# A two-layer attention and feed-forward kernel: one pool of six PSUM banks, rounding steps and masks on other engines, values projected with the keys

## The chip, the cores and the metric

One Trainium2 chip, all eight of its cores. The metric is the device time in microseconds of the slowest core, so a delay that hits one core alone counts in full. Each batch of two is shared by four cores; every core computes the first layer for all 2048 tokens of its batch and the second layer's queries for 512 tokens of its own.

## The reference, cut to what matters

The input `x` is [2, 2048, 256]. Four residual blocks follow one another:

```
x = x + latent_attention(layernorm(x))   # 8 heads of 128, keys and values from 2 latent groups of 32
x = x + ffn(layernorm(x))                # 256 -> 704 -> 256, weights and activations in blockwise FP4
x = x + rotary_attention(layernorm(x))   # 16 heads of 16, one key/value head, biases, rotary embedding
x = x + ffn(layernorm(x))
# attention: softmax(mask(q k^T) * scale) v, causal; scores in float32
# FP4, along the last dimension in blocks of 16:
scale = max(max|block| / 6, 1e-12); q = GRID[searchsorted(MID, |x / scale|)] * sign(x) * scale
GRID = 0, 0.5, 1, 1.5, 2, 3, 4, 6
h = silu(xq @ wq_gate.T) * (xq @ wq_up.T); ffn = fp4(h) @ fp4(w_down).T
```

## The kernel before, in words

The work is two phases that overlap at their border. The **latent** phase normalizes four chunks of 512 tokens, turns them (`turn_x`), projects keys, queries and values (`key` L1203 to L1211, `query` L1192 to L1202, `value` L1213), copies them by DMA into stacks (`latent_q_stack`, `latent_k_stack`), and then works through eight units (two key/value groups times four chunks, in the order 0, 1, 3, 2). The **own** phase runs the feed-forward tiles of 128 tokens (16 of the first feed-forward, 4 of the second), and the rotary attention in four units.

A unit has two passes over the same product. In the first, each `piece` (L1223 to L1232) is a matmul of 128 query rows by up to 512 keys, and VectorE reduces it to a maximum per row (`read`, L1560 to L1570). A piece on the diagonal is masked: in the latent phase one VectorE custom instruction adds a mask (`future_q`) to the piece in PSUM and takes the maximum (L1569, followed by a short read-out of its accumulator); pieces off the diagonal use a plain reduce (L1565). The row maxima are turned by TensorE (`turn`, L1239), split in two by VectorE and sent by two DMAs on SyncE's queue (`load_max`, L1138) into two extra rows of the query stack. In the second pass `scores` (L1261 to L1283) multiplies keys by queries with these rows included, so that ScalarE can take the exponent at once (`exp`, L1419). On the diagonal a second matmul of 128 columns adds a mask (L1281). `values` (L1302) and `sums` (L1325) multiply the probabilities; GpSimd adds pairs of probability tiles beforehand (L1504).

**PSUM.** Eight banks: three slots (`ps_slot0` to `2`) for pieces, turned tiles and products; three for scores (`ps_scores0` to `2`), filled in strict rotation, so that score n waits for the exponent of score n - 3; one for the output, one for the sums. The sums bank becomes a fourth slot in the own phase once the latent sums are kept. While no scores of the phase are under way, projections may use score banks as well (`open_banks`, L215).

**FP4 rounding.** For an activation tile (`quant_x`, 256 columns; `quant_h`, 704 columns) and for each of 12 parts of the weights (`round`, 352 columns) there are eight steps on VectorE: block maximum, scale, reciprocal, multiply, then the exponent bits of each element (an integer AND, L2389 and L1619), a maximum and a multiply by a constant (L2391 and L1621), and an addition and a subtraction (L2393, L2395, L1623) that round to the grid. In `quant_h` step 5 is already on ScalarE (L2161).

**What sets the order.** A planner (`Plan.run`, L260) simulates the engines with a cost in ns for each job and writes one fixed order for each engine; the banks are chosen there too. A table `LEAN` adds a bonus or malus to kinds of jobs. Each engine then executes its list in order. `keep_warm` (L323) inserts extra matmuls (L857, `ps_slot<-ident`, 128x512, they compute nothing that is used) where the plan shows TensorE waiting for long. SyncE's queue carries the input loads, the query stacks (L1129), the feed-forward weights (`load_feed_forward`, L993: L995 and L996, 1408 and 704 KB) and the row maxima (L1138). GpSimd's queue carries the key stacks, ScalarE's only the copies of the first chunk's stacks.

## Time and profile before

| what | us |
|---|---|
| three timed runs | 691.38, 697.14, 695.82 |
| their median | 695.82 |
| the profiled execution | 696.22 |
| span of its slowest core (core 4), first to last instruction | 694.4 |
| spans of the other seven cores | 681.2 to 684.9 |
| TensorE busy on core 4 | 673.9 (97%) |
| VectorE busy | 564.5 (81%) |
| ScalarE busy | 378.2 (54%) |
| GpSimd busy | 277.7 (40%) |

The profiled execution is 1.8 us longer than the span of its slowest core; that is what lies around the span. A matmul's busy time includes the filling and draining of the array, so 97% doesn't mean that columns stream for 97% of the time: short waits hide in it, and they show as idle time of the weight load (PEld), which for most matmuls has to follow the same semaphore. The granted clock of TensorE stands in the windows as a share of full speed: 1.00 is 2.4 GHz, 0.50 is 1.2 GHz.

### The profile page before, as it was taken

The page shows a single profiled execution, that of the slowest core. Times are in us where ns is not written, and L with a number is a line of the kernel's source. Part 1 is how long each engine was busy: PE and PEld are TensorE (multiplying, and loading weights), DVE is VectorE, ACT ScalarE, POOL GpSimd, SP SyncE. Part 2 cuts the span into 40 slices and gives each one's busy share as a digit, 9 for nine tenths or more (in the row PEclk, how much of TensorE's full clock was granted, in tenths as well). Part 3 has the DMA queues.
Part 4 walks back from the last instruction along what each step waited for, and adds up shares of the span by engine and source line. Part 5 has one row for each costly group of instructions (what it writes and reads, how often), then busy time and mean ns, then how long its engine had stood idle before and what let it go on. Part 6 is the DMA issues. An engine that isn't in the chain of part 4 may idle for free.

```text
span 694.4 us, 13430 instructions; the slowest of 8 cores (681.2 to 694.4 us)
## 1 busy us (share of the span) xinstructions
PE 673.9 (97%) x4197; PEld 397.1 (57%) x4197; DVE 564.5 (81%) x1420; ACT 378.2 (54%) x773; POOL 277.7 (40%) x303
## 2 busy tenths in 40 slices
PE   8997999999999999999999999999999999999997
PEld 4564555555545545556566688786755343355675
DVE  2375699999988889888889999999998999736483
ACT  3441436451755756557977644553626646777731
POOL 5231007462876785775776453341332000001120
PEclk9997699999999999999999999999999999999999
DMA  8664022004000000000000031000010000000000
GB/s 237 151 142 145 2 62 57 10 3 108 17 2 2 1 17 2 2 17 2 2 17 1 1 67 25 2 1 1 1 32 2 1 1 1 1 2 1 1 17 15
DMA packets 20190, 20.38 MB, mean 29 GB/s; under 512 B 7034, under 2 KB 15228, under 8 KB 20092
## 3 DMA queue, kind: packets, MB, share of 16 engines
q1 hardware_dynamic: 18876, 17.17, 10.0%
q0 software_dynamic: 768, 1.57, 0.9%
q10 hardware_dynamic: 480, 0.79, 0.5%
q8 instruction: 38, 0.62, 0.4%
q14 instruction: 28, 0.23, 0.1%
HBM read 10.24 MB, written 0.59 MB: 16 GB/s over the span
## 4 chain that ended last, share of the span: by engine, by line
PE 80%; DVE 11%; issue 5%; ACT 3%; POOL 0%; POOLq 0%; ACTq 0%; DVEq 0%
PE ps_slot L1231 11%; PE ps_scores L1278 11%; PE ps_out L1302 8%; PE ps_slot L2008 6%; PE ps_out L1942 4%; PE ps_scores L1922 4%; PE ps_sums L1325 4%; PE ps_slot L1896 3%; PE ps_slot L2027 3%; PE ps_scores L2008 2%; PE ps_out L857 2%; DVE rotary_piece_max L2310 2%; PE ps_scores L2027 2%; PE ps_scores L1201 1%; PE ps_scores L1281 1%
## 5 line engine op out<-in xcount | busy, mean ns | idle before, releaser
L1419 ACT ACTIVATE probs<-ps_scores 128x512 f32<-128x512 f32 (+1 forms) x320 | 149.2, 542 | 103.7 <-issue 34.3
L1504 POOL TENSOR_TENSOR latent_both<-probs 128x512 f32<-128x512 f32 (+2 forms) x144 | 160.0, 1135 | 76.6 <-ACT probs L1419 56.9
L1565 DVE TENSOR_REDUCE latent_piece_max<-ps_slot 128x1 f32<-128x512 f32 x192 | 119.9, 680 | 14.2 <-PE ps_slot L1231 13.1
L1231 PE MATMUL ps_slot<-latent_k_stack,latent_q_stack 96*128 96x512 f32 (+3 forms) x320 | 122.8, 427 | 1.1 <-DVE latent_piece_max L1565 0.6
L1278 PE MATMUL ps_scores<-latent_q_stack,latent_k_stack 98*128 98x512 f32 (+1 forms) x320 | 116.6, 408 | 4.0 <-issue 3.6
L2066 ACT ACTIVATE probs<-ps_scores 128x512 f32<-128x512 f32 (+3 forms) x160 | 72.8, 552 | 29.9 <-PE ps_scores L1922 16.2
L1231 PEld LDWEIGHTS ps_slot<-latent_k_stack,latent_q_stack 96*128 96x128 f32 x320 | 59.4, 195 | 42.2 <-DVE latent_piece_max L1565 17.4
L1278 PEld LDWEIGHTS ps_scores<-latent_q_stack,latent_k_stack 98*128 98x128 f32 x320 | 62.3, 197 | 29.2 <-ACT probs L1419 18.1
L1569 DVE CUSTOM_DVE_ANT_0 ps_slot<-ps_slot,future_q 128x128 f32<-128x128 f32 (+3 forms) x128 | 59.9, 513 | 19.2 <-PE ps_slot L1231 18.9
L1302 PE MATMUL ps_out<-probs,latent_v_tiles 128*32 128x512 f32 (+3 forms) x640 | 68.1, 544 | 0.0
L2231 POOL TENSOR_TENSOR tile_rstd<-tile_spread,minus_half 128x1 f32<-128x1 f32 x20 | 13.2, 658 | 111.0 <-DVE tile_spread L2363 110.9
L2245 POOL TENSOR_TENSOR rotary_quantized<-rotary_h_work,rotary_h_scale 128x704 f32<-128x704 f32 x20 | 28.2, 1412 | 68.2 <-DVE rotary_h_work L2393 56.6
L1922 PE MATMUL ps_scores<-rotary_q_stack,rotary_k_stack 98*128 98x512 bf16 (+3 forms) x160 | 48.1, 349 | 0.4
L2310 DVE TENSOR_REDUCE rotary_piece_max<-ps_slot 128x1 f32<-128x512 f32 x72 | 45.5, 675 | 1.9 <-PE ps_slot L1896 1.8
L1896 PE MATMUL ps_slot<-rotary_k_stack,rotary_q_stack 96*128 96x512 bf16 x120 | 43.4, 386 | 2.3 <-DVE rotary_piece_max L2310 1.3
L2393 DVE SCALAR_TENSOR_TENSOR rotary_h_work<-rotary_h_bits,rotary_h_work 128x704 f32<-128x704 f32 x40 | 35.9, 896 | 2.2 <-ACT rotary_h_bits L2161 2.1
L2161 ACT ACTIVATE rotary_h_bits<-rotary_h_bits,lift 128x704 f32<-128x704 f32 x20 | 17.7, 886 | 34.3 <-DVE rotary_h_bits L2389 34.2
L2312 DVE CUSTOM_DVE_ANT_0 ps_slot<-ps_slot,future_own 128x512 f32<-128x512 f32 x48 | 32.8, 715 | 2.8 <-PE ps_slot L1896 2.7
L2027 PE MATMUL ps_slot<-w_down_T,rotary_hidden_T 128*128 128x256 f32 x144 | 33.4, 382 | 0.3 <-ACT rotary_hidden_T L2106 0.3
L1942 PE MATMUL ps_out<-probs,rotary_v_tiles 128*32 128x512 f32 (+3 forms) x320 | 33.4, 534 | 0.0
L1302 PEld LDWEIGHTS ps_out<-probs,latent_v_tiles 128*32 128x32 f32 x640 | 17.0, 110 | 28.4 <-issue 25.1
L1325 PE MATMUL ps_sums<-latent_both,ones 128*32 128x512 f32 (+2 forms) x288 | 32.9, 529 | 0.0
(286 smaller groups left out, 1237.9 us busy)
## 6 DMA issues: line engine op xcount, KB each, us to landing
latent_q_stack<-w_gate_up_T_high SPq DMA_DIRECT2D x28, 128.0 KB, 2.4
x_tok<-in_x SPq DMA_DIRECT2D x4, 512.0 KB, 10.1
latent_q_stack<-w_gate_up_T_low SPq DMA_DIRECT2D x14, 128.0 KB, 2.4
latent_inverse_all<-latent_inverse SPq DMA_DIRECT2D x28, 64.0 KB, 2.1
latent_k_stack<-latent_k_part POOLq DMA_DIRECT2D x24, 64.0 KB, 2.8
raw_gu<-in_w_gu SPq DMA_DIRECT2D x1, 1408.0 KB, 10.4
probs<-in_wqT_a SPq DMA_DIRECT2D x1, 1024.0 KB, 9.4
probs<-in_wo_a SPq DMA_DIRECT2D x1, 1024.0 KB, 11.0
```

Of the source, the lines that this page charges most:

```text
L1231: nc.tensor.matmul(out[:, 0:w], stacks.q[0:MROW, u % att.ring, row * P:(row + 1) * P], stacks.k[0:MROW, g % att.kv_groups, c * CH:c * CH + ...
L1278: last = nc.tensor.matmul(out[:, off:], stacks.k[:, g % att.kv_groups, n * P:(n + 1) * P], stacks.q[:, u % att.ring, bank * CH + off:(bank ...
L1302: last = nc.tensor.matmul(ps_o[32 * h:32 * h + 32, off:], stacks.v[:, n, vg:vg + 32], probs[:, s % att.probs_slots, h, off:], start=n == 0 ...
L1325: last = nc.tensor.matmul(ps_n[32 * h:32 * h + 32, off:], kept["ones"][:], both[:, added.index(pair) % SUM_BUFFERS, h, off:], start=n == 1 ...
L1419: nc.scalar.activation(probs[:, s % att.probs_slots, bank, off:], ps_s[number % SCORE_BANKS][:, off:], ACT.Exp, scale=att.scale).then_inc( ...
L1504: nc.gpsimd.tensor_tensor(both[:, a % SUM_BUFFERS, bank, off:], probs[:, 2 * pair % att.probs_slots, bank, off:], probs[:, (2 * pair + 1) ...
L1565: nc.vector.reduce_max(piece_max[:, u, row, c:c + 1], scored, AX_X).then_inc(slot_read, 1)
L1896: nc.tensor.matmul(out[:, 0:w], stacks.q[0:MROW, own_chunk, row * P:(row + 1) * P], stacks.k[0:MROW, 0, c * CH:c * CH + w], start=True, st ...
L1922: last = nc.tensor.matmul(out[:, :, off:], stacks.k[:, 0, n * P:(n + 1) * P], att.heads_of(stacks.q[:, units[u][1], bank * CH:(bank + 1) * ...
L1942: last = nc.tensor.matmul(att.heads_of(ps_o[32 * h:32 * h + 32, :], off), stacks.v[:, n, 0:32], att.heads_of(probs[:, s % att.probs_slots, ...
L2027: last = nc.tensor.matmul(out[:, 0:D], hidden_t[:, c, :], w_down[:, c, :], start=c == 0, stop=c == HB - 1)
L2066: nc.scalar.activation(att.heads_of(probs[:, s % att.probs_slots, bank], off), att.heads_of(ps_s[number % SCORE_BANKS][:], off), ACT.Exp, ...
```

## The change

Five things change, and with them every engine's order, since the planner is run anew with a new `LEAN` table.

1. **Banks.** The three slots and three score banks become one pool of six (`ps_bank0` to `5`). Pieces, turned tiles and products may use banks 0 to 3, scores banks 5 down to 2. A score no longer follows the exponent of three scores before; it takes the first bank that is free.
2. **Latent piece masks.** A diagonal piece gets a second matmul of 128 bf16 columns (L1207 of the new kernel) that adds `future_q`; VectorE then uses the plain reduce for all 320 pieces. 128 instructions of 128x128 are added on TensorE; 128 custom instructions and 128 accumulator read-outs become 128 reduces.
3. **Rounding.** The AND and the max-multiply disappear. ScalarE writes |x| times 2^22 as bf16 (`grain`), and two `scalar_tensor_tensor` on VectorE take the maximum with 1.5 * 2^22 and add or subtract. Seven steps instead of eight. On VectorE this removes one pass of 704 columns for each of 20 tiles, two of 256 for each of 20 tiles, and two of 352 for each of 12 weight parts. On ScalarE it adds one pass of 256 columns for each of 20 tiles and one of 352 for each of 12 parts; the pass of 704 columns is there before and after.
4. **Values.** `key` projects keys and values in one go (128 output rows instead of 64, same 512 columns). ScalarE copies the value half out (`keep_v`, 4 of 64x512), and `value` is 4 transposes of 128x64 a chunk instead of 8 matmuls.
5. **Weights load.** The two DMAs of the feed-forward weights move from SyncE's queue to ScalarE's.

The number of filler matmuls (128x512 on `ident16`) falls from 99 to 60.

```diff
-SCORE_BANKS = 3
-SLOTS = 3
+BANKS = 6
+SLOT_BANKS = 4
+SCORE_BANKS = 4
...
-    "latent": {"add": 8250, "from_piece": 14550, "keep": 15350, "piece": -2000, "query": 20000, "round": 1800, "stack": -17150, "sums": -1000, "turn": -5800, "turn_gu": 1000, "values": -8600},
+    "latent": {"add": 10600, "exp": 41850, "from_absorb": -8000, "piece": -250, "query": 13900, "scores": -500, "sums": 52550, "turn_gu": -15100, "turn_x": 100, "values": -8800},
...
-        found = list(range(SLOTS))
-        if phase == "own" and self.placed.get(("latent", "keep_sums")):
-            found.append(SUMS_BANK)
-        if key in self.early and not self.scoring[phase] and (phase == "latent" or self.scores_left["latent"] == 0):
-            found += range(SLOTS, SLOTS + SCORE_BANKS)
-        return found
+        if key[1] == "scores":
+            return list(range(BANKS - 1, BANKS - SCORE_BANKS - 1, -1))
+        found = [SUMS_BANK] if phase == "own" and self.placed.get(("latent", "keep_sums")) else []
+        alone = key in self.early and not self.scoring[phase] and (phase == "latent" or self.scores_left["latent"] == 0)
+        return found + list(range(BANKS if alone else SLOT_BANKS))
...
-            p.job("stack", "SP", ("load_weights",), 4500, lands=9000)
+            p.job("load_weights", "ACT", ("load_weights",), 1400, [("stack", c, len(att.pairs) - 1)], lands=11000)
...
-                last = nc.tensor.matmul(out[0:kv_rows, :], raw.kv_down[:, k, 0:kv_rows], xn_t[:, k, :], start=k == 0, stop=k == DC - 1)
+                last = nc.tensor.matmul(out[:], raw.kv_down[:, k, :], xn_t[:, k, :], start=k == 0, stop=k == DC - 1)
...
             for t in range(tiles):
-                for k in range(DC):
-                    last = nc.tensor.matmul(out[:, t * v_cols:(t + 1) * v_cols], xn_t[:, k, t * P:(t + 1) * P], raw.kv_down[:, k, kv_rows:],
-                                            start=k == 0, stop=k == DC - 1)
+                last = nc.tensor.transpose(out[:, t * v_cols:(t + 1) * v_cols], v_turned[kv_rows:, t * P:(t + 1) * P], ident[kv_rows:, kv_rows:])
...
-            nc.tensor.matmul(out[:, 0:w], stacks.q[0:MROW, u % att.ring, row * P:(row + 1) * P],
-                             stacks.k[0:MROW, g % att.kv_groups, c * CH:c * CH + w], start=True, stop=True).then_inc(slot_filled, 1)
+            last = nc.tensor.matmul(out[:, 0:w], stacks.q[0:MROW, u % att.ring, row * P:(row + 1) * P],
+                                    stacks.k[0:MROW, g % att.kv_groups, c * CH:c * CH + w], start=True, stop=not masked)
+            if masked:
+                pe.wait_ge(raw.masks_ready, 3)
+                last = nc.tensor.matmul(out[:, w - P:w], kept["ident16"][:], kept["future_q"][:], start=False, stop=True)
+            last.then_inc(slot_filled, 1)
...
-            wait(pe, probs_ready, number - SCORE_BANKS + 1)
...
+            out = free_slot(op)
...
+        def keep_v(c):
...
+            nc.scalar.activation(v_turned[kv_rows:, :], slot(("key", c))[kv_rows:, :], ACT.Copy).then_inc(values_kept, 1)
...
+            elif op[0] == "quant_x" and op[2] == 4:
+                act.wait_ge(x_step, STEPS * TILE_ORDER.index(op[1]) + 4)
+                nc.scalar.activation(x_grain[:], x_work[:], ACT.Abs, scale=GRAIN).then_inc(x_step, 1)
...
-            nc.vector.tensor_tensor_reduce(out=scored, in0=scored, in1=kept["future_q"][:, CH - w:CH], scale=1.0, scalar=3 * NEG,
-                                           op0=ALU.add, op1=ALU.max, accum_out=piece_max[:, u, row, c:c + 1]).then_inc(slot_read, 1)
+            nc.vector.reduce_max(piece_max[:, u, row, c:c + 1], slot(op[1:])[:, 0:w], AX_X).then_inc(slot_read, 1)
...
-            elif k == 4:
-                ins = nc.vector.tensor_scalar(bits[:].bitcast(I32), work[:].bitcast(I32), EXP_MASK, None, ALU.bitwise_and)
-            elif k == 5:
-                ins = nc.vector.tensor_scalar(bits[:], bits[:], 1.0, ROUND, ALU.max, ALU.mult)
             else:
-                ins = nc.vector.tensor_tensor(work[:], work[:], bits[:], ALU.add if k == 6 else ALU.subtract)
+                ins = nc.vector.scalar_tensor_tensor(work[:], grain[:], 1.5 * GRAIN, work[:], ALU.max, ALU.add if k == 5 else ALU.subtract)
```

How the orders move, at three places.

SyncE's queue around the first row maxima, before. L1129 sends query stacks, L995 and L996 load the weights, L1138 sends the first maxima, L1146 gathers sums.

```order
L1129 DMA latent_q_stack<-w_gate_up_T_low 32x2x512 x4
L1129 DMA latent_q_stack<-w_gate_up_T_high 32x2x512 x4
L995 DMA raw_gu<-in_w_gu 128x11x256
L996 DMA raw_down<-in_w_down 128x2x704
L1138 DMA latent_q_stack<-latent_max_part 1x16x128 x4
```

The same place now (L1105 sends the stacks, L1112 the maxima).

```order
L1105 DMA latent_q_stack<-w_gate_up_T_low 32x2x512 x4
L1105 DMA latent_q_stack<-w_gate_up_T_high 32x2x512 x4
L1112 DMA latent_q_stack<-latent_max_part 1x16x128 x4
L1120 DMA latent_sums_sq<-latent_sums 32x1x16 x4
L1112 DMA latent_q_stack<-latent_max_part 1x16x128 x2
```

The two weight loads no longer stand in front of the maxima on this queue. ScalarE's list at the last chunk's projection, before (L1345 normalizes, L1361 copies a turned chunk, L1385 copies queries, L1364 values, L1392 keys, L1419 is the first exponent):

```order
L1364 ACTIVATE latent_v_tiles<-ps_scores 128x256
L1361 ACTIVATE latent_out<-ps_scores 128x512 x2
L1392 ACTIVATE latent_k_part<-ps_scores 64x512
L1385 ACTIVATE w_gate_up_T_high<-ps_scores 128x512 x2
L1419 ACTIVATE probs<-ps_scores 128x512
```

The same place now (L1330 copies a turned chunk, L1333 values, L1377 is `keep_v`, L1361 copies keys, L1354 queries, L1397 is the first exponent):

```order
L1330 ACTIVATE latent_out<-ps_bank 128x512
L972 DMA raw_gu<-in_w_gu 128x11x256
L973 DMA raw_down<-in_w_down 128x2x704
L1330 ACTIVATE latent_out<-ps_bank 128x512
L1333 ACTIVATE latent_v_tiles<-ps_bank 128x256
L1377 ACTIVATE latent_v_turned<-ps_bank 64x512
L1361 ACTIVATE latent_k_part<-ps_bank 64x512
L1354 ACTIVATE w_gate_up_T_high<-ps_bank 128x512 x2
L1397 ACTIVATE probs<-ps_bank 128x512
```

The weight loads now stand between the two copies of the last turned chunk. TensorE's list where pieces of later units run between the first units' scores, before (L1231 is a piece, L857 a filler):

```order
L857 MATMUL ps_slot0<-ident16 128x512
L1231 MATMUL ps_slot0<-latent_k_stack,latent_q_stack 128x512
L857 MATMUL ps_slot2<-ident16 128x512
L1231 MATMUL ps_slot2<-latent_k_stack,latent_q_stack 128x128
L857 MATMUL ps_slot1<-ident16 128x512
L1231 MATMUL ps_slot1<-latent_k_stack,latent_q_stack 128x128
L857 MATMUL ps_slot0<-ident16 128x512
L1231 MATMUL ps_slot0<-latent_k_stack,latent_q_stack 128x128
```

A like place now, soon after the first `values` (L1203 is a piece, L1207 its mask, L1247 a score, L1250 the score's mask):

```order
L1203 MATMUL ps_bank2<-latent_k_stack,latent_q_stack 128x128
L1207 MATMUL ps_bank2<-future_q,ident16 128x128
L1203 MATMUL ps_bank3<-latent_k_stack,latent_q_stack 128x512
L1247 MATMUL ps_bank5<-latent_q_stack,latent_k_stack 128x256
L1250 MATMUL ps_bank5<-future_k,ident16 128x128
L1203 MATMUL ps_bank0<-latent_k_stack,latent_q_stack 128x512
L1203 MATMUL ps_bank1<-latent_k_stack,latent_q_stack 128x512
L1203 MATMUL ps_bank2<-latent_k_stack,latent_q_stack 128x512
```

No filler is left there, four banks rotate among the pieces, and each diagonal piece is a pair.

## Rows read from the trace of the kernel before

**Rows 1.** Cores: span of each and its mean granted TensorE clock.

```profile
core 4: 694.4 us, clock 0.983
core 7: 684.9 us, clock 0.995
```

**Rows 2.** Windows of core 4: busy (x) of PE PEld DVE ACT POOL, PEclk, DMA share, GB/s.

```profile
75.00:200.00 125.00, 123.89 (x793) 65.38 (x796) 114.89 (x286) 58.74 (x131) 60.84 (x58) 0.97 0.16 36
200.00:375.00 175.00, 174.23 (x1135) 100.54 (x1135) 150.68 (x351) 118.36 (x234) 123.47 (x116) 1.00 0.03 6
375.00:500.00 125.00, 123.06 (x747) 97.08 (x744) 120.00 (x322) 65.06 (x133) 50.44 (x60) 1.00 0.07 14
500.00:600.00 100.00, 96.92 (x577) 41.29 (x576) 89.88 (x201) 55.54 (x119) 9.98 (x15) 0.98 0.03 7
```

**Rows 3.** Waits of PEld (us, times, longest): 75:200, 200:375, 500:600, 600:695.

```profile
PEld ps_slot L1231 <- DVE latent_piece_max L1565: 12.7, 34, 0.8
...
PEld ps_scores L1278 <- ACT probs L1419: 15.5, 28, 0.8
...
PEld ps_slot L1896 <- DVE rotary_piece_max L2310: 11.8, 30, 1.4
...
PEld ps_scores L1922 <- ACT probs L2066: 8.6, 23, 0.8
```

**Rows 4.** DMA issues of 48 to 64 us, core 4; last column us to landing.

```profile
latent_k_stack<-latent_k_part POOLq DMA_DIRECT2D x7, 64.0 KB, 4.0
latent_q_stack<-latent_max_part SPq DMA_DIRECT2D x2, 8.0 KB, 10.1
```

**Rows 5.** Timeline of TensorE at the first score: core 4, then core 0.

```profile
62.38 0.77 PE L1278 MATMUL ps_scores<-latent_q_stack,latent_k_stack 98*128 98x512 f32 x1 [3.61 <-issue]
...
59.83 0.47 PE L1278 MATMUL ps_scores<-latent_q_stack,latent_k_stack 98*128 98x512 f32 x1 [1.66 <-DVE latent_piece_max L1569]
```

**Rows 6.** Window of core 4 just behind that wait, columns as in rows 2.

```profile
62.00:83.00 21.00, 20.62 (x86) 13.57 (x90) 12.72 (x34) 6.96 (x16) 0.78 (x1) 0.51 0.01 2
```

**Rows 7.** Timeline of TensorE, value projection of one chunk, core 4.

```profile
23.54 1.89 PE L1219 MATMUL ps_slot<-raw_kv_down,latent_out 128*128 128x64 f32 x16
```

**Rows 8.** Timeline of TensorE, core 0: masked scores back to back.

```profile
258.65 0.34 PE L1278 MATMUL ps_scores<-latent_q_stack,latent_k_stack 98*128 98x384 f32 x1
...
258.87 0.48 PE L1278 MATMUL ps_scores<-latent_q_stack,latent_k_stack 98*128 98x512 f32 x1
...
259.24 0.48 PE L1231 MATMUL ps_slot<-latent_k_stack,latent_q_stack 96*128 96x512 f32 x1
```

**Rows 9.** Chain that ended last: eighteen bare matmuls of 512 or 384 columns.

```profile
315.60 3.80 PE ps_slot L2008 x18
```

**Rows 10.** Groups of VectorE by form: busy, mean ns | idle before.

```profile
L1565 DVE TENSOR_REDUCE latent_piece_max<-ps_slot 128x1 f32<-128x512 f32 x192 | 119.9, 680 | 14.2 <-PE ps_slot L1231 13.1
...
L1569 DVE CUSTOM_DVE_ANT_0 ps_slot<-ps_slot,future_q 128x512 f32<-128x512 f32 x32 | 21.6, 713 | 5.8 <-PE ps_slot L1231 5.6
...
L2389 DVE TENSOR_SCALAR rotary_h_bits<-rotary_h_work 128x704 int32<-128x704 int32 x20 | 11.9, 597 | 0.0
...
L2389 DVE TENSOR_SCALAR rotary_x_bits<-rotary_x_work 128x256 int32<-128x256 int32 x20 | 6.8, 341 | 0.1
...
L2391 DVE TENSOR_SCALAR rotary_x_bits<-rotary_x_bits 128x256 f32<-128x256 f32 x20 | 6.6, 331 | 0.1
...
L1619 DVE TENSOR_SCALAR latent_round_bits<-latent_round_work 128x352 int32<-128x352 int32 x12 | 5.1, 427 | 0.2
...
L1621 DVE TENSOR_SCALAR latent_round_bits<-latent_round_bits 128x352 f32<-128x352 f32 x12 | 4.6, 384 | 0.3
```

**Rows 11.** Group of ScalarE by form, columns as in rows 10.

```profile
L2156 ACT ACTIVATE rotary_x_source<-x_tok,tile_shift,tile_rstd 128x256 f32<-128x256 f32 x16 | 9.5, 596 | 6.0 <-DVE rotary_x_work L2395 5.0 <-PE ps_slot L1231 0.5 <-DVE tile_shift L2368 0.5
```

**Rows 12.** Windows of L2389 alone (count of rounding steps by stretch).

```profile
200.00:375.00 175.00, 6.32 (x10) 1.00 0.03 6
375.00:500.00 125.00, 8.71 (x22) 1.00 0.07 14
```

229 lines of the change are left out of this document (95 added, 134 removed).

## The prediction

> **What bounds the kernel now.** I read the cores first. The slowest, core 4, spans 694.4 us at a mean clock of 0.983; the next, core 7, spans 684.9 [rows 1]. The metric is the slowest core, so some 9.5 us belong to something that one core has and the others don't. The other numbers I read on core 4, by stretch.
>
> Then the windows [rows 2]. VectorE is at 114.89 of 125 us from 75 to 200, 150.68 of 175 from 200 to 375, 120.00 of 125 from 375 to 500 and 89.88 of 100 from 500 to 600. TensorE shows as all but full everywhere, but this hides short waits. So third come the waits of the weight load [rows 3]: from 75 to 200 it waits 12.7 us for VectorE to empty a piece's slot (diagonal pieces not counted), from 200 to 375 15.5 us for an exponent to empty a score bank (28 times, 0.8 us at most), from 500 to 600 11.8 us for VectorE again, from 600 on 8.6 us for exponents. The kernel is therefore bound by two engines in turn: TensorE waits briefly and often for VectorE, in the middle for ScalarE, although ScalarE is busy for only 118.36 of 175 us there. That is a shortage of banks and of order, not of ScalarE.
>
> Last I asked what core 4 has alone. Its first score starts at 62.38 us after 3.61 us of idle time, core 0's at 59.83 after 1.66 [rows 5]; right behind it TensorE's clock is granted at 0.51 for 21 us [rows 6], the lower of its two levels. The first score needs the first row maxima. Their two DMAs of 8 KB on SyncE's queue took 10.1 us to land, while key stacks of 64 KB from GpSimd's queue took 4.0 in the same stretch [rows 4]. In front of the maxima on SyncE's queue stand the 2.1 MB of feed-forward weights.
>
> **The change part by part.** The sum is made against the profiled execution, 696.2 us, which is 0.4 above the median of 695.8; the 1.8 us around the span stay.
>
> *Weights on ScalarE's queue.* The maxima are now first on their queue, and the new order puts the weight loads behind the first copy of the last turned chunk, about when the maxima go out. If a queue's own backlog made them late, they land well before TensorE has finished the pieces and projections ahead of the first score. On every core the idle time there goes (1.66 to 3.61 us), and core 4 keeps its clock. The likeliest slowest core is then one like core 7: 694.4 - 684.9 = 9.5, plus the wait of the ordinary core, of which I count 1.0 because the new order has only two pieces between the next turn and the scores. Term: **-10.5** (bounds 0 and -13). ScalarE has to issue two DMAs between two copies; the second turned half, and behind it keys and queries of the last chunk, can be late by that, covered by 16 pieces of the second unit.
> The row shows only that one queue was slow and another not. The Trainium skill (DMA: Bandwidth & Descriptors, "Queues, rings and completion order") says that SyncE and ScalarE each own a ring on the same 16 DMA engines, that descriptors of a ring are taken in order, and that an engine alternates between rings by packets. By it, small maxima on their own ring no longer stand behind the weights, and the term holds; if only the total traffic counted, they would land as late as before and the term would be near 0.
>
> *Values with keys.* A chunk's value projection is 16 records in 1.89 us [rows 7], 0.12 each; 4 transposes are 4 records, 0.47. Four chunks: 5.7 us less on TensorE. The key projection streams the same 512 columns. Two of the four stood where TensorE fills time or waits for inputs, and masks of 32 pieces are added in the same stretch. Term: **-1** (0 to -5). The four new copies on ScalarE (`keep_v`) are in front of the key copies; ScalarE waits in that stretch for TensorE anyway.
>
> *Masks on TensorE.* No row shows a masked piece; the masked score is the same pair. A masked score of 384 columns takes 258.87 - 258.65 = 0.22 us, of 512 columns 259.24 - 258.87 = 0.37 [rows 8]. Eighteen bare matmuls (twelve of 512, six of 384 columns) take 3.80 us [rows 9], so 0.23 and 0.17 each. The mask costs 0.05 or 0.14. I take 0.07, nearer the cheap case since three quarters of the diagonal pieces are shorter than 512: 128 x 0.07 = 9 us (6 to 18). Where TensorE waits for VectorE (75 to 200) half of it falls into waits. Term: **+4** (0 to +12).
>
> *Work that leaves VectorE.* Rounding [rows 10]: a tile loses 0.597 + 0.341 + 0.331 = 1.27 us, a weight part 0.427 + 0.384 = 0.81. Masks: 713 against 680 ns, 0.03 us for each of 128, about 4 us in all; the read-outs lie beside the next instruction. The remaining two passes have the size of the old ones. By stretch:
> - 75 to 200: five weight parts (4.1) and some 55 masks (1.8) make 5.9 us less of 114.9, against 12.7 us of waits for it. Term **-5**.
> - 200 to 375: seven parts (5.7), 38 masks (1.2) and five tiles (ten of L2389, two a tile [rows 12]) (6.3) make 13 us less; above all a fourth bank is open to scores where TensorE waited 15.5 us for three. A wait of 0.5 us hides some 0.2 us of a matmul that still runs. I take a third of the 15.5. Term **-6** (0 to -13).
> - 375 to 500: eleven tiles [rows 12], 14 us less of 120.0. TensorE has little to give: products and projections fill it (PEld 97.08 of 125, the highest of all stretches). Term **-4** (0 to -10).
> - 500 to 600: no tile is rounded here and rotary pieces keep their VectorE mask. Banks alone help little when VectorE paces. Term **-1** (0 to -4).
> - 600 on: waits of 8.6 us for exponents; a bank more. Term **-2** (+1 to -4).
>
> *Rounding on ScalarE.* The 704-column step is there before and after. New are 20 of 256 columns and 12 of 352. The price of one lies between the 341 ns of the VectorE step it replaces and the 596 ns of a 256-column pass with scale and bias [rows 10, 11]; I take 0.5, so 16 us in all. ScalarE has 57 us free between 200 and 375 and 60 between 375 and 500 [rows 2]. Each adds two crossings to a tile's chain, while it takes two VectorE steps out; counted as 0, hidden by other tiles and pieces on VectorE. Without that cover it is +0.2 us a tile, +4.
>
> *Fillers.* 39 fewer; they only fill idle time, 0 in the sum (see the rival).
>
> Sum: -10.5 - 1 + 4 - 5 - 6 - 4 - 1 - 2 = -25.5; 696.2 - 25.5 = 670.7, so **671 us**.
>
> **Rivals.**
> *A, the maxima are still late.* The weights share the DMA engines with everything, and on a core whose ScalarE is early they may even go out first. For it: the windows' traffic is near its peak behind that moment. Against: the key stacks' 4.0 us beside 10.1. Without the first term: 696.2 - 15 = **681**.
> *B, relief is hidden.* TensorE is the chain nearly everywhere; if the waits only move (a bank is free, but the probabilities or the maxima are next), only the first term and TensorE's own balance stay: 696.2 - 10.5 - 5.7 + 9 = **689**. Against it: the waits named in rows 3 end with exactly the resources that are widened.
> *C, slower: the clock.* Among the pieces, where TensorE waits for VectorE, the fillers are gone. If TensorE falls to its lower clock there for 21 us as in rows 6, it does some 10 us of work in them, so one such fall costs up to 10 us; the 9.5 us of rows 1 say the same. Two more of them on one core, with the first one still there and half the stretch terms (15 / 2 = 8): 696.2 + 20 - 8 = **708**. It decides from the second fall of one core on. For it: core 4 fell after a single wait of 3.61 us. The Trainium skill (TensorE: Matmul & The Clock Gate, "HAM oscillation — how this bites in real kernels") tells that gaps between bursts of matmuls bring the clock down again and again; by it, a kernel with fewer fillers pays at each pause, which is this rival. Against: fewer pauses and 128 more matmuls in the same stretches.
> *D, deeper.* With four banks on each side and VectorE lighter, most of the waits of rows 3 go: twice the stretch terms, **658**.
>
> **How the numbers follow.** Forecast 0.52, D 0.13, A 0.12, B 0.15, C 0.08. The range runs from D to just above B: 658 to 691; outside lie C and the tails of D. A measurement of this kernel tells about 1% from no change, here 688.9 to 702.8. Faster by over 1%: forecast, D, A and nearly half of B, 0.83; within 1%: the rest of B and the edge of C, 0.10; slower: 0.07.
>
> **What would show it.** First score: the maxima land within some 4 us, TensorE has no wait over 1 us before it, and no core has 20 us at the lower clock there; spans of the eight cores lie within 4 us. TensorE: waits for exponents between 200 and 375 fall from 15.5 to under 10, a masked piece starts its successor 0.04 to 0.14 us later. VectorE: busy time over the span falls by 35 to 45 us. ScalarE's rises by about 18. I am wrong on the first term if the maxima still take 8 us or more, or if another core falls; on the stretches if the waits of PEld carry other names with the same sum; in the sign if the lower clock holds for over 40 us of the slowest core.

## The result and the profile after

The changed kernel takes 673.16 us, the median of four timed runs, beside 696.48 for the kernel before on the same chip. The ratio is 0.967, with a 95% interval of 0.960 to 0.974. The forecast was 671 us with a range of 658 to 691. The profiled execution took 673.39 us, against 696.22 before, so there are 22.8 us to explain. In one of the four runs (703.37 us), and in some of the later kernels, the cores of one die or both show a lower granted clock than in the other runs, whatever the kernel; the times given count such runs unless it is said, the ratios and their intervals leave them out.

The view of the cores comes first, as before:

```profile
core 0: 670.1 us, clock 0.989
core 1: 666.7 us, clock 0.997
core 2: 668.5 us, clock 0.995
core 3: 670.1 us, clock 0.989
core 4: 669.0 us, clock 0.992
core 5: 671.6 us, clock 0.989
core 6: 670.3 us, clock 0.989
core 7: 668.9 us, clock 0.992
```

The cores now lie within 4.9 us instead of 13.2 (681.2 to 694.4). The fastest went from 681.2 to 666.7, which is 14.5; the distance between slowest and fastest gave 8.3 more. 14.5 + 8.3 = 22.8, the whole difference. Every core but one still shows 0.995 or less, and the spans follow the clock. The page of core 5 gives the engines' shares, then the chain that ended last:

```profile
PE 655.3 (98%) x4238; PEld 394.6 (59%) x4238; DVE 529.0 (79%) x1208; ACT 391.3 (58%) x807; POOL 278.7 (42%) x301
...
PE 77%; issue 15%; DVE 2%; DMA 2%; SPq 1%; ACT 1%; POOL 0%; POOLq 0%; ACTq 0%; DVEq 0%
```

VectorE lost 35.5 us (564.5 before), ScalarE gained 13.1 (378.2 before). In the windows of core 5, which answer to [rows 2], VectorE is down by 15.3 us between 200 and 375 and by 7.3 between 375 and 500, but not from 75 to 200, since more of the work now falls there (seven weight parts instead of five, 171 pieces instead of 168):

```profile
75.00:200.00 125.00, 124.83 (x872) 69.93 (x868) 114.81 (x227) 71.05 (x145) 71.73 (x66) 1.00 0.15 36
200.00:375.00 175.00, 175.00 (x1195) 108.05 (x1186) 135.36 (x295) 126.94 (x256) 122.41 (x116) 1.00 0.02 6
375.00:500.00 125.00, 123.61 (x739) 95.16 (x737) 112.69 (x292) 61.26 (x129) 46.41 (x54) 0.99 0.09 18
500.00:600.00 100.00, 97.70 (x634) 39.61 (x634) 87.60 (x204) 61.46 (x132) 5.61 (x12) 1.00 0.01 2
```

The waits of the weight load, in the order of [rows 3] (75:200, 200:375, 500:600, 600 on):

```profile
PEld ps_bank L1203 <- DVE latent_piece_max L1549: 2.1, 11, 0.3
...
PEld ps_bank L1247 <- ACT probs L1397: 7.0, 18, 0.8
...
PEld ps_bank L1871 <- DVE rotary_piece_max L2279: 8.6, 30, 0.8
...
PEld ps_bank L1889 <- ACT probs L2033: 5.8, 12, 0.8
```

So 12.7 became 2.1, 15.5 became 7.0, 11.8 became 8.6 and 8.6 became 5.8. Between 500 and 600 us, though, another wait grew by what this one lost. The waits for exponents there, before and after:

```profile
PEld ps_scores L1922 <- ACT probs L2066: 5.3, 12, 0.8
...
PEld ps_bank L1889 <- ACT probs L2033: 8.4, 24, 0.8
```

11.8 + 5.3 = 17.1 before, 8.6 + 8.4 = 17.0 after: in that stretch the waits only changed their name.

At the first maxima (DMA issues of core 5, 48 to 66 us) the 10.1 us of [rows 4] are gone:

```profile
raw_gu<-in_w_gu ACTq DMA_DIRECT2D x1, 1408.0 KB, 9.4
latent_k_stack<-latent_k_part POOLq DMA_DIRECT2D x12, 64.0 KB, 2.2
raw_down<-in_w_down ACTq DMA_DIRECT2D x1, 704.0 KB, 12.1
latent_q_stack<-latent_max_part SPq DMA_DIRECT2D x4, 8.0 KB, 2.3
```

TensorE has no idle time at the first score on any core. But something new stands in the timeline of core 5, ahead of the first piece, and a window just behind it has TensorE at the lower of its two levels (clock 0.50):

```profile
32.44 1.25 PE L834 MATMUL ps_out<-ident 128*128 128x512 bf16 x5
36.30 0.44 PE L1203 MATMUL ps_bank<-latent_k_stack,latent_q_stack 96*128 96x128 f32 x1 [2.61 <-issue]
```

```profile
36.20:46.20 10.00, 9.90 (x37) 7.20 (x37) 5.48 (x14) 3.23 (x6) 0.72 (x1) 0.50 0.65 151
490.20:493.40 3.20, 3.20 (x16) 0.48 (x16) 2.72 (x3) 0.45 (x1) 2.35 (x1) 0.50 0.01 4
```

Before the first piece five fillers run, then TensorE waits 2.61 us for the stacks, and the clock falls for 10.2 us. All eight cores show this, with falls of 3.4, 6.8 or 10.2 us, and six of them the second, short fall near 490 (3.4 us). I had not looked at this place. In the kernel before the wait of this stretch stood ahead of a key projection, at 30 to 34 us, behind eleven fillers; 1.1 to 1.4 us were left of it, and no core fell there.

### The profile page after: what moved, and what is told of

It reads as the page before. It is cut to its first block, busy times and chain, and to the rows that moved or that the text cites. A ratio compares the mean times of both kernels' runs of the same rounds, so it can differ in the third digit from the quotient of the medians.

```text
span 671.6 us, 13310 instructions; the slowest of 8 cores (666.7 to 671.6 us)
## 1 busy us (share of the span) xinstructions
PE 655.3 (98%) x4238; PEld 394.6 (59%) x4238; DVE 529.0 (79%) x1208; ACT 391.3 (58%) x807; POOL 278.7 (42%) x301
## 4 chain that ended last, share of the span: by engine, by line
PE 77%; issue 15%; DVE 2%; DMA 2%; SPq 1%; ACT 1%; POOL 0%; POOLq 0%; ACTq 0%; DVEq 0%
PE ps_bank L1203 12%; PE ps_bank L1247 12%; PE ps_out L1271 9%; PE ps_bank L1975 8%; PE ps_bank L1994 5%; PE ps_sums L1294 4%; PE ps_sums L1975 2%; DMA x_tok<-in_x 2%; PE ps_bank L1949 2%; PE ps_out L1909 2%; PE ps_sums L1994 2%; PE ps_bank L1175 2%; PE ps_bank L1889 1%; PE ps_bank L1207 1%; PE ps_bank L1250 1%
## 5 line engine op out<-in xcount | busy, mean ns | idle before, releaser
L1397 ACT ACTIVATE probs<-ps_bank 128x512 f32<-128x512 f32 (+1 forms) x320 | 153.2, 540 | 82.2 <-PE ps_bank L1247 22.7
L1549 DVE TENSOR_REDUCE latent_piece_max<-ps_bank 128x1 f32<-128x512 f32 (+3 forms) x320 | 172.6, 600 | 33.2 <-PE ps_bank L1207 19.4
L1203 PE MATMUL ps_bank<-latent_k_stack,latent_q_stack 96*128 96x512 f32 (+3 forms) x320 | 119.9, 422 | 2.6 <-issue 2.6
L1247 PE MATMUL ps_bank<-latent_q_stack,latent_k_stack 98*128 98x512 f32 (+1 forms) x320 | 118.0, 410 | 0.2
L2033 ACT ACTIVATE probs<-ps_bank 128x512 f32<-128x512 f32 (+3 forms) x160 | 74.2, 551 | 34.9 <-PE ps_bank L1893 16.9
L1203 PEld LDWEIGHTS ps_bank<-latent_k_stack,latent_q_stack 96*128 96x128 f32 x320 | 62.2, 198 | 26.6 <-issue 13.4
L1247 PEld LDWEIGHTS ps_bank<-latent_q_stack,latent_k_stack 98*128 98x128 f32 x320 | 60.2, 192 | 23.2 <-ACT probs L1397 12.2
L2200 POOL TENSOR_TENSOR tile_rstd<-tile_spread,minus_half 128x1 f32<-128x1 f32 x20 | 12.7, 633 | 110.6 <-DVE tile_spread L2332 110.5
L1889 PE MATMUL ps_bank<-rotary_q_stack,rotary_k_stack 98*128 98x512 bf16 (+3 forms) x160 | 47.6, 350 | 0.7 <-ACT probs L2033 0.3
L2279 DVE TENSOR_REDUCE rotary_piece_max<-ps_bank 128x1 f32<-128x512 f32 x73 | 45.5, 677 | 0.1
L1994 PE MATMUL ps_bank<-w_down_T,rotary_hidden_T 128*128 128x256 f32 x180 | 41.6, 380 | 0.1
L1207 PE MATMUL ps_bank<-future_q,ident 128*128 128x128 bf16 x128 | 30.2, 240 | 0.0
## 6 DMA issues: line engine op xcount, KB each, us to landing
x_tok<-in_x SPq DMA_DIRECT2D x4, 512.0 KB, 11.8
```

Of the source, the lines that this page charges most:

```text
L1203: last = nc.tensor.matmul(out[:, 0:w], stacks.q[0:MROW, u % att.ring, row * P:(row + 1) * P], stacks.k[0:MROW, g % att.kv_groups, c * CH:c ...
L1247: last = nc.tensor.matmul(out[:, off:], stacks.k[:, g % att.kv_groups, n * P:(n + 1) * P], stacks.q[:, u % att.ring, bank * CH + off:(bank ...
L1397: nc.scalar.activation(probs[:, s % att.probs_slots, bank, off:], slot(("scores", *op[1:]))[:, off:], ACT.Exp, scale=att.scale).then_inc(p ...
L1549: nc.vector.reduce_max(piece_max[:, u, row, c:c + 1], slot(op[1:])[:, 0:w], AX_X).then_inc(slot_read, 1)
L1889: last = nc.tensor.matmul(out[:, :, off:], stacks.k[:, 0, n * P:(n + 1) * P], att.heads_of(stacks.q[:, units[u][1], bank * CH:(bank + 1) * ...
L1994: last = nc.tensor.matmul(out[:, 0:D], hidden_t[:, c, :], w_down[:, c, :], start=c == 0, stop=c == HB - 1)
```

## The experiments

Each experiment ran beside runs of the kernel before, and ratios are to these; the 95% interval stands in brackets.

**The queue of the weights.** In the changed kernel this moves one call:

```
 ScalarE:  elif op[0] == "load_weights":
-              inputs.load_feed_forward(act)
+              return
 SyncE, behind the last stack of the second chunk:
+              inputs.load_feed_forward(sp)
```

> The changed kernel with one part undone: the 2.1 MB of feed-forward weights are issued from SyncE's queue again, behind the last query stack of the second chunk and so in front of the first row maxima; the order on all engines stays. Theory (the queue's own backlog delays the maxima): the first maxima take 8 to 10 us to land instead of 2.2, TensorE waits 1.5 to 4 us before the first score, where it waited for nothing, and the time rises by 2 to 4 us (675 to 677), by up to 10 (683) if a core falls to the lower clock behind that wait. Rival (only the total traffic counts): the maxima land as before, no wait, 673.

Measured: 674.17 us, ratio 0.969 (0.965 to 0.973), against 0.967: no difference that can be told. The maxima did land late, 5 to 8 us after their issue on all cores (core 5: issued at 50.2 and 50.8, landed at 57.2 and 58.3). Yet TensorE waits for nothing; in its timeline on core 5 the score follows a piece without a gap:

```profile
60.91 0.73 PE L1205 MATMUL ps_bank<-latent_k_stack,latent_q_stack 96*128 96x512 f32 x2
61.48 0.40 PE L1249 MATMUL ps_bank<-latent_q_stack,latent_k_stack 98*128 98x512 f32 x1
```

The maxima are late behind the weights, as the theory said, but in the new order nothing hangs on it. The part of the theory about time falls.

The opposite edit, this one part alone in the kernel before:

```
 ScalarE, behind the copy ("turn_x", 3, 0):
+    inputs.load_feed_forward(act)
```

> The kernel before with this one part alone: its feed-forward weights are issued from ScalarE's queue behind the first copy of the last turned chunk; nothing else moves. Theory: the first maxima land in under 4 us instead of 10.1, the idle time before the first score (1.66 to 3.61 us) goes, no core has 20 us at the lower clock there, and the slowest core is one of those with the short falls of before: 684 to 687 us in all instead of 696. Rival 1: the maxima are still late, 696. Rival 2: the wait goes but the clock of core 4 falls all the same, 693 to 695.

Measured: 691.97 us, ratio 0.995 (0.991 to 0.998): 4 us, not 10. Seven cores wait for nothing at the first score, but core 5 still does:

```profile
raw_gu<-in_w_gu ACTq DMA_DIRECT2D x1, 1408.0 KB, 10.2
raw_down<-in_w_down ACTq DMA_DIRECT2D x1, 704.0 KB, 13.4
latent_k_stack<-latent_k_part POOLq DMA_DIRECT2D x8, 64.0 KB, 4.6
latent_q_stack<-latent_max_part SPq DMA_DIRECT2D x2, 8.0 KB, 6.4
```

The 6.4 are the middle of two. The first maximum went out at 50.3, 0.2 us ahead of the first of the two weight loads, and landed after 1.8 us. The second went out at 50.9, 0.4 us behind that load of 1.4 MB (and 0.4 ahead of the one of 0.7 MB), and landed after 11.1, although the weights were on another queue. On the other cores the second took 5.5 to 8.1 us. Core 5 then waited 2.43 us and fell for 20.5 us. Three others (0, 2 and 7) had falls of 13.7 to 20.5 us near 502, where two cores of the kernel before had falls of 6.8; the edit touches nothing there, and why these are longer stays open. So here a small DMA is late when it is issued behind the large load, though on another queue. In the changed kernel both maxima start ahead of the weights, by 0.8 and 0.2 us. How little of a lead is too little, the run with the table of before shows below.

A second attempt issues the weights one copy later, so behind both maxima, and adds two fillers each at ("own", "key", 3) and the piece behind it, near 499 us:

```
-    if op[1:] == ("turn_x", 3, 0):
+    if op[1:] == ("turn_x", 3, 1):
         inputs.load_feed_forward(act)
+plan.warm["own", "key", 3] = 2
+plan.warm["own", "piece", 1, 13, 0, 512, False] = 2
```

> The kernel before with its weights on ScalarE's queue behind the second copy of the last turned chunk (so behind both first maxima; 0.2 us ahead of the second one, core 5 still waited 2.4 us and fell), and two fillers each on TensorE ahead of the key projection near 499 us and ahead of the piece behind it, where three cores of the last such run fell for 14 to 20 us. Theory (all that the slowest core has over the others is the lower clock at these two places): both maxima land in 2 to 3 us on every core, no core has 14 us or more at the lower clock, the slowest core spans 683 to 685 and the time is 685 to 687. Rival (falls come elsewhere instead, or the cores differ for another reason): 690 to 696.

Measured: 695.05 us, ratio 0.999 (0.997 to 1.000): a miss. Both maxima land in 1.9 to 3.5 us everywhere and nothing falls near 501, but the wait has moved to the next DMA in line. Key stacks take 7.0 us on core 5, against 4.2 on core 3, and the first piece that needs them waits:

```profile
69.15 0.79 PE L1233 MATMUL ps_slot<-latent_k_stack,latent_q_stack 96*128 96x512 f32 x1 [4.81 <-DVE latent_max_part L1593]
```

(The releaser named there had long been done.) Five cores waited 2.2 to 4.8 us there and fell for 10 to 17 us; the three that did not span 680.5 to 682.6. In the order of before, the 2.1 MB found someone who waits at each of the three places tried.

**The clock at the first pieces.** In the changed kernel:

```
 plan.keep_warm(WARM, 2600.0)
+plan.warm["latent", "piece", 0, 0, 0, 128, True] = 16
+plan.warm["own", "piece", 1, 0, 0, 512, False] = 3
```

> The changed kernel with more fillers on TensorE at two places: 16 instead of 5 before the first piece (where it waited 2.5 to 2.6 us for the stacks and every core's clock then fell for 3.4 to 10.2 us) and 3 before the first piece of the fifth own unit near 487 us (where it waited 0.64 us and most clocks fell for 3.4 us). Theory (these short pauses bring the clock down, and it costs up to half of the time at the lower level): no core has the lower clock between 34 and 60 us nor at 487 to 494, the first score starts 2 to 5 us earlier, and the time is 666 to 670. Rival (that stretch waits for copies and stacks and not for TensorE): the clock stays up but the time is 672 to 674. Rival 2 (the fillers themselves delay the pieces): 1 us slower.

Measured: 668.85 us (668.72 to 670.45), ratio 0.962 (0.960 to 0.965); its five runs lie below all those of the changed kernel (672.9 or more). The theory holds for both places together. The cores of the changed kernel tell them apart: core 2, with 6.8 us at the lower clock at the first pieces and no second fall, spans 668.5, and cores 4 and 7, with the same first fall and the second as well, span 669.0 and 668.9. So the second is worth some 0.4 us, and nearly all of the gain is the first. The timeline of core 5:

```profile
32.90 3.63 PE L836 MATMUL ps_out<-ident 128*128 128x512 bf16 x16
36.66 0.30 PE L1205 MATMUL ps_bank<-latent_k_stack,latent_q_stack 96*128 96x128 f32 x1
```

and its window over 34 to 48 us, now at full clock:

```profile
34.00:48.00 14.00, 13.87 (x69) 7.63 (x67) 10.30 (x30) 7.68 (x16) 4.81 (x10) 1.00 0.74 166
```

The eight cores span 664.6 to 666.9 us. The later experiments on the changed kernel stand on this one, since its cores hardly differ; those for which the planner makes a new order have the 16 fillers alone.

**The masks.** VectorE adds the mask again, with TensorE's second matmul gone:

```
-                                    stacks.k[...], start=True, stop=not masked)
-            if masked:
-                pe.wait_ge(raw.masks_ready, 3)
-                last = nc.tensor.matmul(out[:, w - P:w], kept["ident16"][:], kept["future_q"][:], start=False, stop=True)
+                                    stacks.k[...], start=True, stop=True)
 VectorE, for a masked piece:
+            nc.vector.tensor_tensor_reduce(out=scored, in0=scored, in1=kept["future_q"][:, CH - w:CH], scale=1.0, scalar=3 * NEG,
+                                           op0=ALU.add, op1=ALU.max, accum_out=piece_max[:, u, row, c:c + 1])
```

Without the added fillers:

> The changed kernel with one part undone: the masks of the 128 diagonal latent pieces are added by VectorE while it takes the maximum, as in the kernel before; no second matmul. Order and banks stay. Theory (the second matmul costs TensorE 0.07 to 0.13 us each and half of it falls on the path): TensorE is busy 9 to 15 us less, VectorE some 4 more, and the time falls by 2 to 6 us (667 to 671). Rival (VectorE paces this stretch and TensorE's addition is hidden): same or up to 3 us slower, 673 to 676.

Measured: 679.97 us, but each of its executions has two or more cores at a granted clock near 0.95; in the profiled one they are cores 6 and 7. The cores 0 to 5 span 662.1 to 665.1 us, against 666.7 to 671.6 in the changed kernel. With the added fillers:

> The kernel with more fillers (668.85 us) and, besides, the masks of the diagonal latent pieces on VectorE again (no second matmul). In the run without the added fillers the six cores of undisturbed clock spanned 662.1 to 665.1 us, against 666.7 to 671.6 with the masks on TensorE. Theory (the second matmul costs the path 4 to 5 us net): 664 to 665 us, better than both kernels. Rival (the lighter stretch of that run came from fewer microseconds at the lower clock, not from the masks): 667 to 669.

Measured: 665.7 us, the median of five of its six runs (664.63 to 669.60; the sixth, 752.07, has four cores at a clock of 0.81 to 0.85 and is left out), ratio 0.958 (0.955 to 0.960). The fastest and the slowest core:

```profile
core 3: 661.5 us, clock 1.000
...
core 6: 662.8 us, clock 0.997
```

The median of the eight is 661.75, against 665.0 for the kernel with more fillers: the masks on TensorE cost 3 us. The step was right in sign and near in size (+4). This version, about 30 us below the kernel before, is the best one measured.

**The values.** A chunk's values are 16 matmuls of 64 columns again, without the copy (`keep_v`):

```
-            pe.wait_ge(values_kept, op[1] + 1)
             for t in range(tiles):
-                last = nc.tensor.transpose(out[...], v_turned[...], ident[...])
+                for k in range(DC):
+                    last = nc.tensor.matmul(out[...], xn_t[:, k, t * P:(t + 1) * P], raw.kv_down[:, k, kv_rows:],
+                                            start=k == 0, stop=k == DC - 1)
```

> The kernel with more fillers (668.85 us) and values projected apart again (16 small matmuls a chunk instead of a copy and four transposes; no copy of the values on ScalarE), order and banks unchanged. Theory of the prediction (5.7 us less on TensorE, only 1 us of it on the path since these places wait for inputs): 669 to 671. Rival (this stretch is TensorE's own chain, so the 1.4 us of each chunk count): 672 to 675.

Measured: 675.39 us, ratio 0.970 (0.968 to 0.973). Seven cores span 669.4 to 670.2, with a median of 669.9, which is 4.9 more than with the values projected with the keys. The first score starts 3.6 us later (core 0: 62.0 against 58.4); the value projection of the fourth chunk comes behind it, near 82 us. The rival was right: nearly all of the 5.7 us stand on the path.

**VectorE's relief.** The absolute value as two passes on VectorE, in place of the one on ScalarE, for tiles and weight parts alike, and kept in f32 instead of bf16:

```
-    nc.scalar.activation(h_grain[:], h_work[:], ACT.Abs, scale=GRAIN)
+    nc.vector.tensor_scalar(grain.bitcast(I32), work.bitcast(I32), 0x7FFFFFFF, None, ALU.bitwise_and)
+    nc.vector.tensor_scalar(grain[:], grain[:], GRAIN, 0.0, ALU.mult, ALU.max)
```

> The kernel with more fillers (668.85 us), with the absolute value of the rounding taken on VectorE in two passes (bit mask, then product) instead of on ScalarE; order and banks stay, so VectorE carries about the load of the kernel before again, some 30 us more busy. Theory (the relief of VectorE is worth 8 to 10 us, what the terms for 75 to 500 us hold for the rounding): 676 to 680. Rival (the relief is hidden, banks and order carried the gain): 669 to 671.

Measured: 699.40 us, ratio 1.005 (1.003 to 1.007), so 30 us slower than with more fillers. VectorE is 44 us busier (572.7 against 528.8 on core 3), 9 more than core 3 of the kernel before, so this takes away more than the relief. A part of the 30 is clock: ahead of its last 3 us each core has 10 to 24 us at the lower level, which costs at most half of that; in the kernel with more fillers they have 3.4 at most. Then the planner was told, with the job moved to VectorE and its durations raised:

> The changed kernel with the absolute value on VectorE in two passes, where the planner knows of it and makes its own order; 16 fillers before the first piece. With the order kept it took 699 us. VectorE is busy some 44 us more than in the changed kernel and 9 more than in the kernel before. Theory (the relief is worth half of what VectorE's busy time changes where it paces, and the rest of the 30 was an order that didn't fit): 680 to 690. Rival (VectorE's load is hidden once the order fits): 669 to 675.

Measured: 699.48 us, ratio 1.005 (1.003 to 1.008). Neither theory nor rival: with this table, a new order does not give back anything.

**The banks.** The same order with a fourth bank less on each side; a routine walks through the order and deals each use the bank of its three that is free first by the plan (7 of the 1212 uses found none of theirs free and took another):

```
-SLOT_BANKS = 4
-SCORE_BANKS = 4
+deal(plan, slots=3, scores=3)
```

> The kernel with more fillers (668.85 us), with the same order of work on every engine but three banks dealt to pieces and tiles and three to scores instead of four and four that overlap (7 of 1212 uses take another bank, since none of the three was free there in this order). Theory (the fourth bank took away TensorE's waits for exponents between 200 and 375 us, 15.5 us of them before): the waits come back in part, 674 to 680. Rival (the order is what counts): 669 to 671.

Measured: 705.35 us, ratio 1.014 (1.012 to 1.016), 36 us slower. Waits of core 3 between 75 and 600 us:

```profile
PEld ps_bank L1240 <- DVE latent_piece_max L1586: 18.6, 63, 0.8
PEld ps_bank L1284 <- ACT probs L1434: 14.9, 35, 0.8
PEld ps_bank L1908 <- DVE rotary_piece_max L2316: 10.8, 33, 0.5
```

The waits of before are back in kind and size: core 3 of the kernel before has 17.7, 18.1 and 11.8 us of these three in the same window. But the time is higher than before by 9 us. The planner's own order for 3 and 3, with the changed table, does not help:

> The changed kernel with three banks for pieces and tiles and three for scores, where the planner makes its own order for them (with the changed table of leanings) instead of keeping the order for four and four; 16 fillers before the first piece as in the kernel with more fillers. With the order kept it took 705 us. Theory (a fourth bank is worth what the waits for exponents and pieces say, some 6 to 12 us, and the rest of the 36 was an order that didn't fit): 676 to 684. Rival (the banks themselves are worth more than the whole change): 695 or more.

Measured: 724.46 us, ratio 1.042 (1.038 to 1.045). Part of that is clock: its cores span 704.8 to 722.2, with 14 to 17 us at the lower clock near 58 us on four cores, and 17 more near 101 us on two of these. On core 1 (0.998) it is 704.8.

**The order.** Every edit is in, only the planner's table is that of before, so the order is new once more and not that of the kernel before:

```
 LEAN = {
-    "latent": {"add": 10600, "exp": 41850, ...},
-    "own": {"center": 22250, ...},
+    "latent": {"add": 8250, "from_piece": 14550, ...},
+    "own": {"down": -500, ...},
 }
```

> The changed kernel with every edit in it but the planner's table of leanings, which is that of the kernel before; 16 fillers before the first piece. Theory (the resources, banks and VectorE's relief, carry the gain and any order near it does): 672 to 678. Rival (the gain needs an order made for these resources; the kept orders of the last two runs, 30 and 36 us slower, point that way): 684 or more.

Measured: 697.77 us, ratio 1.005 (1.002 to 1.007). All five changes together, the masks' 3 us against them and the values' 5 for them, gain nothing with the table made for the kernel before. Two cores stay at 0.998, and even they span 686.5 and 688.6, where the kernel with more fillers has 665 and the two fastest of before have 681.2 and 681.9. The waits of core 0 between 75 and 600 us in this run, in the kernel with more fillers and in the kernel before:

```profile
PEld ps_bank L1248 <- ACT probs L1398: 19.2, 41, 0.8
PEld ps_bank L1204 <- DVE latent_piece_max L1550: 13.9, 31, 1.2
```

```profile
PEld ps_bank L1249 <- ACT probs L1399: 12.0, 39, 0.8
...
PEld ps_bank L1205 <- DVE latent_piece_max L1551: 4.0, 17, 0.8
```

```profile
PEld ps_scores L1278 <- ACT probs L1419: 18.1, 32, 0.8
PEld ps_slot L1231 <- DVE latent_piece_max L1565: 17.9, 45, 1.1
```

With four banks and a light VectorE, TensorE waits for exponents as long as before (19.2 and 18.1) and for pieces not much less (13.9 and 17.9). Even the wait ahead of the first score is back, 0.7 to 4.7 us on seven cores, with the weights on ScalarE's queue. Core 6, a timeline and the window behind it:

```profile
50.27 0.44 PE L1204 MATMUL ps_bank<-latent_k_stack,latent_q_stack 96*128 96x384 f32 x1
50.56 0.23 PE L1208 MATMUL ps_bank<-future_q,ident 128*128 128x128 bf16 x1
55.50 0.77 PE L1248 MATMUL ps_bank<-latent_q_stack,latent_k_stack 98*128 98x512 f32 x1 [4.71 <-issue]
```

```profile
52.20:62.00 9.80, 6.50 (x17) 3.45 (x18) 2.90 (x5) 1.68 (x3) 0.00 (x0) 0.50 0.52 148
```

TensorE was ready for the score at 50.8, 4.0 us after the first maximum was issued (46.8), and the second landed at 55.4. In the kernel before that stretch was 8.8 us (cores 0 and 4), in the changed one it is 11.3 (core 5). That stretch, which the order sets, decides whether late maxima are seen.

And the second maximum was late on seven cores although on all eight both maxima started ahead of both weight loads, the second by some 0.08 us. The issuing instructions take 0.4 to 1.3 us here, and it is their ends that sort the cores. On core 0 the second maximum's ended 0.07 us ahead of that of the 1.4 MB; it landed in 2.6 us, and this is the core without a wait. On the seven others it ended 0.02 to 0.75 us behind, and the maximum took 4.0 to 8.0 us. Core 6 (start and length of the issuing instructions; the first maximum takes 0.57 of the 1.90 us):

```profile
46.79 1.90 SPq L1113 DMA_DIRECT2D latent_q_stack<-latent_max_part  x2
...
47.48 0.46 ACTq L973 DMA_DIRECT2D raw_gu<-in_w_gu  x1
```

Over the twelve traces with the weights on ScalarE's queue, 144 of the 192 first maxima (two a core) ended their issue ahead of the 1.4 MB and landed in 1.8 to 5.0 us; 48 ended it behind and landed in 3.9 to 11.1. This is read from the traces; no run tests it by itself.

## Why the prediction held, and where it did not

The time was 673.2 for a forecast of 671, inside the range. That it came so near is luck in part: several of its steps were wrong or mis-sized, and two of these, fillers (4 us too low) and values (4 too high), offset each other.

*Weights on ScalarE's queue, -10.5.* Everything that was to be seen came: maxima in 2.2 us, no wait, no fall of 20 us there, spans near each other (4.9 us apart, 4 foretold). The distance between slowest and fastest core gave 8.3 of the 10.5. But the step that named the queue as the cause failed. With the queue alone the kernel before gains 4 us, and with the queue undone the changed kernel loses nothing. What holds is the order: there are 11.3 us between the first maximum and the first score instead of 8.8, and with the queue undone the second maximum was there at most 8.8 us after the issue of the first. The small weight that I gave to rival A (only the total traffic counts) was too small for the mechanism: issued behind 1.4 MB of the other queue, a DMA of 8 KB took 5 to 11 us. That agrees with the Trainium skill (DMA: Bandwidth & Descriptors, "Queues, rings and completion order") only in that the other queue's DMA was served at all before the weights were done (they landed at 60.7 and 64.7 on that core, the maximum at 62.0). The conclusion that I drew from it, that a ring of its own protects a small transfer, is the one that the run refutes.

*Fillers, 0.* Wrong, and it was rival C in small. Ahead of the wait of this stretch stand five fillers instead of eleven, the pause behind them is 2.3 to 2.6 us instead of 1.1 to 1.4, and it brought every core to the lower clock for 3.4 to 10.2 us, and this with the shorter fall near 490 cost 4 us (673.2 to 668.9). I looked for lost fillers among the pieces and not at the border ahead of them. The Trainium skill's warning (TensorE: Matmul & The Clock Gate, "HAM oscillation — how this bites in real kernels") about pauses between bursts was borne out here, already by a pause of 2.3 to 2.6 us, shorter than the waits in that section's example.

*Values with keys, -1.* The mechanism was right, the place was not: I held that two of the four chunks stood where TensorE waits. Measured: -4.9, close to its bound of -5. Three of the four chunks stand ahead of the first score, and that stretch is TensorE's own chain.

*Masks, +4.* Measured +3. The price of one was too low and the hidden part too small. A timeline of TensorE in the changed kernel, core 5:

```profile
46.85 0.48 PE L1203 MATMUL ps_bank<-latent_k_stack,latent_q_stack 96*128 96x512 f32 x1
47.17 0.23 PE L1207 MATMUL ps_bank<-future_q,ident 128*128 128x128 bf16 x1
47.21 0.48 PE L1203 MATMUL ps_bank<-latent_k_stack,latent_q_stack 96*128 96x512 f32 x1
```

A masked piece of 512 columns starts its successor after 0.36 us, a bare matmul of this size takes 0.23 [rows 9], so one mask is 0.13, near the upper of the two prices. At that price 128 of them would be 17 us, and 3 show; the price on shorter pieces was not read.

*Rounding on ScalarE, 0.* One pass took 0.42 us (256 columns) or 0.50 (352), for the 0.5 assumed. ScalarE's busy time rose by 13 for the 18 foretold, partly since the 704-column pass (L2131) takes 795 ns where the one before (L2161) took 886. No wait of TensorE names it.

*The relief of VectorE and the banks, -18 in five stretches.* What is left of the 14.5 us of the fastest core (which has a short fall in it), with masks and values at their measured sizes, is 14.5 + 3.3 - 4.9 = 12.9. The waits that I named did shrink as foretold (15.5 to 7.0 for "under 10"), except that those of 500 to 600 us only changed their name, and VectorE's busy time fell by 35.5 for 35 to 45. But the terms are no sum of prices of resources. Take either resource away in this order, and 30 or 36 us are lost, more than the whole change gains; keep both and give back the table, and 21 to 24 us are lost on cores of nearly full clock. The steps that took "a third of the 15.5" or set "5.9 us less" against a wait came near in size by luck. What was measured is that the gain belongs to resources and order together. The table alone is worth 29 us with all resources kept, so an order planned with a table that was made for another kernel says little of a resource. Whether a table made anew for three banks, or for rounding on VectorE, would come near 673 was not tried, nor the kernel before with the new table; so the resources' own worth stays open; with the two tables at hand it can't be told apart.

Rival B (relief hidden) is near to what the run with the table of before shows, where the waits stay and the cores near full clock gain nothing. I should have seen it as a question about the table. And one sum of the prediction is off: twice the stretch terms, as rival D has them, would be 671 - 18 = 653 and not 658, so the range should have begun there; 673 lies far from both.

## What to carry to other kernels

- With an order that is planned ahead, free resources and the order made for them are one change. Before an edit's worth is read from waits, plan it with the old table too: here all the resources with the old table gained nothing, and the new order without one of the resources lost more than the whole gain.
- A fall of the clock is looked for at each pause whose fillers an edit has changed, also where the edit has no business. Eleven more fillers of 0.23 us in one pause and three in another, pauses that were there anyway, were worth 4 us, nearly all of it from the first.
- A big load is to be issued behind the small transfers that someone waits for, and where the next ones are not yet due; here a queue of its own did not protect a small transfer, and a lead of 0.08 us at the start of the issue was not enough.

## What the runs showed of the hardware

- In the kernel before with its weights on ScalarE's queue, a DMA of 8 KB on SyncE's queue landed in 1.8 to 1.9 us when its issue started 0.2 us ahead of that of 1.4 MB on ScalarE's queue, and in 5.5 to 11.1 us when it started 0.4 us behind. Core 5 and core 7 ran the same program side by side and had 11.1 and 5.8. A lead of 0.2 us at the start was not always enough: in the changed kernel such DMAs took 2.1 to 4.5 us, the 4.5 where the issuing instruction ended behind that of the load (core 7).
- TensorE's clock fell on all cores at a pause of 2.3 to 2.6 us; with the pause filled, it fell on none there, nor in the kernel before at one of 1.1 to 1.4. Near 490 it fell on six of eight cores behind a pause of 0.64 us among small matmuls, which all eight had; with three fillers in it, on none.
- A scalar_tensor_tensor of 704 columns on VectorE took 955 ns with one operand in bf16 and 907 ns with both in f32. The kernel before, with both in f32 as well, had 896 ns. The short format did not make it faster; here are the two groups, of the changed kernel and of the one with the absolute value on VectorE:

```profile
L2358 DVE SCALAR_TENSOR_TENSOR rotary_h_work<-rotary_h_grain,rotary_h_work 128x704 f32<-128x704 bf16 x40 | 38.2, 955 | 4.7 <-ACT rotary_h_grain L2131 4.4
```

```profile
L2372 DVE SCALAR_TENSOR_TENSOR rotary_h_work<-rotary_h_grain,rotary_h_work 128x704 f32<-128x704 f32 x40 | 36.3, 907 | 0.9
```
